# Expert layers: the second layer with stationary weights and a transposed result

## The chip, the cores and the metric

The kernel runs on one core of a Trainium2 chip. The metric is device time in microseconds (us) of one execution. The core has a matrix engine (TensorE, PE in the profile, whose weight loads are shown as PEld), a vector engine (VectorE, DVE), an engine for pointwise functions (ScalarE, ACT), a general engine (GpSimd, POOL) and an engine that issues transfers (SyncE, SP). TensorE takes one operand as stationary weights and lets the other move through; it writes only to PSUM, in eight banks of 512 float32 columns. The other engines bring results from PSUM to SBUF.

## What is computed

A block of six sublayers on x of 4 x 512 tokens with 256 features: expert layer, rotary attention, the same expert layer again, a float8 feed-forward, windowed attention, the feed-forward again. Only the expert layer is touched:

```python
gate = tokens @ gate_weight.T                 # 2048 tokens, 8 experts
top1 = argmax(gate); C = int(1.25 * T / E)    # 320 slots for each expert
h = gelu(einsum('ech,ehi->eci', dispatch_data, wi))   # 256 -> 1024
expert_out = einsum('eci,eih->ech', h, wo)            # 1024 -> 256
ans = einsum('tec,ech->th', combine_weights, expert_out)
```

It runs twice (phases moe0 and moe1) on the same weights.

## The kernel before

`moe_phase` normalises and routes the tokens, scatters them to a DRAM array of slots (320 rows for each expert), and then goes through the eight experts in order on every engine (`in_pairs`: experts 0 and 1 written out, 2 to 5 in a loop of two rounds, 6 and 7 written out). Each float32 factor is split into a high part (rounded to fp32r) and a low part (the rest), and a product is three products: high by high, and each low part by the other's high part. The engines meet by semaphores alone, and each runs its own instructions in order.

One expert e, with the lines of the profile:

- SP loads wi (256 x 1024) and wo (1024 x 256) two experts ahead, into one of two buffers (L202, L204), and the slots (L208, L210). Once the result is in `ys`, it stores it (L242, L244).
- PE, first layer (L516): eight chunks of 128 hidden features. A chunk is six matmuls, with a 128 x 128 piece of wi stationary and the 320 slots moving, into one of three banks `hp`. ACT applies gelu to each chunk (L322, to `hg`), and DVE splits it: a cast to `h_h` (L433) and a subtraction to `h_l` (L434), after which `h_split` counts up.
- PE then transposes the slots of expert e+1 (L504: six float32 transposes, for two feature halves and three slot tiles of 128, 128 and 64 rows, into the two banks `xp`). ACT copies them out as high part (`slots_hi`, L314), and DVE takes the low part (`slots_lo`, L412).
- Behind `slots_hi`, ACT makes the high parts of the next weights (`split_hi`, L308 and L309), and POOL the low parts (`split_lo`, L277 for wi and L280 for wo). PE waits for the low part of wi (`wi_lo`) ahead of the next expert's first layer and for that of wo (`wo_lo`) ahead of its second layer.
- PE, second layer (L527): for each of the eight chunks, three slot tiles of 128 (they start at 0, 128 and 192, so that the last two overlap by 64 slots) times three products: 72 matmuls with a 128 x 128 piece of `h` stationary and 256 columns of wo moving, into three banks `yp`.
- DVE copies the three banks to `ys` (L445) when `m2` has counted the end of the second layer, and only then goes on to the next expert's chunks.

In moe1 DVE also rounds the feed-forward's weights to float8 in six pieces of six instructions (`round_piece`, L89 to L95): one behind the chunks of expert 0, two behind expert 1, two behind expert 6 and one behind expert 7. They stand ahead of that expert's copies to `ys`.

Of the kernel before, what the change touches and what calls it, by code (L numbers as in the profile page):

```python
# [23 lines left out]
class Chain:  # L24
# [10 lines left out]
    def wait(self):  # L35

        self.eng.wait_ge(self.sem, self.n)
# [29 lines left out]
def in_pairs(eng, n, body):  # L67

    for i in range(2):
        body(i, 0, i)  # L70
    with eng.Fori(1, n // 2 - 1) as g:
        for j in range(2):
            body(2 * g + j, g, j)
    for i in range(n - 2, n):
        body(i, i // 2, i % 2)
# [25 lines left out]
def moe_phase(nc, sems, tag, glob, x_src, gate_weight, wi, wo, slots_dram, y_dram, prepare=None):  # L101
# [8 lines left out]
    CAP = int(1.25 * NTOK / E)  # L110
    CAP = max(CAP + CAP % 2, 4)
    KF = FF // P
    TS = [0, P, CAP - P]
    LASTW = CAP - 2 * P
    HRING = 3
    QS = 4
    QT = T // QS
    ZROWS = 4
    FILLS = E * CAP // (ZROWS * P)

    with ExitStack() as stack:
# [38 lines left out]
        hg = mem.sb("hg", [P, KF, CAP], F32)  # L160
        h_h = mem.sb("h_h", [P, KF, CAP], F32R)
        h_l = mem.sb("h_l", [P, KF, CAP], F32R)
        ys = mem.sb("ys", [P, 3, D], F32)
        ready = 0 if x_src is not None else 1
        zeros = h_l
        bank = [mem.ps(f"bank{i}", [P, 512]) for i in range(8)]
        gate_ps, rank_ps, tr_ps, gw_ps = bank[0:2], bank[4:6], bank[2:4], bank[6]
        hp, yp, xp = bank[0:3], bank[3:6], bank[6:8]

        s = {n: mem.sem(n) for n in (  # L170
            "gw_in const fill zeroed mvs rsd xn tr xev logit lm exp oh rk idx scat "
            "t_done xs_hi xs_lo w_hi wi_lo wo_lo m1 gelu h_split m2 y_sb y_out gTs round dve pool").split()}
        x_in = [mem.sem(f"x_in{q}") for q in range(QS)]
        if prepare:

# [16 lines left out]
        @block.sync  # L192
        def _(sp):
            if x_src is not None:
                xv = x_src.rearrange("b s d -> (b s) d").rearrange("(t p) d -> p t d", p=P)
                for q in range(QS):
                    sp.dma_start(X[:, q * QT:(q + 1) * QT, :], xv[:, q * QT:(q + 1) * QT, :]).then_inc(x_in[q], 16)
            if x_src is not None:
                sp.dma_start(gw[:, :], gate_weight).then_inc(s["gw_in"], 16)

            def load_weights(e, j):
                sp.dma_start(wi_raw[:, j], wi[bass.ds(e, 1)].rearrange("a (k p) f -> p (a k) f", p=P)  # L202
                             ).then_inc(w_in[j], 16)
                sp.dma_start(wo_raw[:, j], wo[bass.ds(e, 1)].rearrange("a (k p) d -> p (a k) d", p=P)  # L204
                             ).then_inc(w_in[j], 16)

            def load_slots(e, j):
                sp.dma_start(xg[:, j, 0:2, :], slots_dram[bass.ds(e * CAP, 2 * P), :]  # L208
                             .rearrange("(c p) d -> p c d", p=P)).then_inc(xg_in[j], 16)
                sp.dma_start(xg[0:LASTW, j, 2, :], slots_dram[bass.ds(e * CAP + 2 * P, LASTW), :]  # L210
                             ).then_inc(xg_in[j], 16)

            if x_src is not None:

                sp.wait_ge(s["fill"], 1)
                for q in range(FILLS):
                    sp.dma_start(slots_dram[q * ZROWS * P:(q + 1) * ZROWS * P, :]
                                 .rearrange("(p r) d -> p (r d)", r=ZROWS),
                                 f32(zeros[:, :, :]).rearrange("p k c -> p (k c)")[:, 0:ZROWS * D]
                                 ).then_inc(s["zeroed"], 16)  # L220
            load_weights(0, 0)
            load_weights(1, 1)
            sp.wait_ge(s["scat"], 16 * T)
            load_slots(0, 0)
            load_slots(1, 1)
            if prepare:
                for n in ("gate", "up"):
                    sp.dma_start(raw_weight(n), prepare[n][0].rearrange("(k p) c -> p k c", p=P)).then_inc(r_in[n], 16)

            def expert(e, g, j):  # L230
                if prepare and isinstance(e, int) and e == E - 2:
                    sp.wait_ge(r_done, 2)
                    sp.dma_start(raw_weight("down"), prepare["down"][0].rearrange("(k p) c -> p k c", p=P)
                                 ).then_inc(r_in["down"], 16)
                if not (isinstance(e, int) and e >= E - 2):
                    sp.wait_ge(s["wi_lo"], e + 1)
                    sp.wait_ge(s["wo_lo"], e + 1)
                    load_weights(e + 2, j)
                    sp.wait_ge(s["t_done"], e + 1)
                    load_slots(e + 2, j)  # L240
                sp.wait_ge(s["y_sb"], e + 1)
                sp.dma_start(y_dram[bass.ds(e * CAP, 2 * P), :].rearrange("(c p) d -> p c d", p=P),  # L242
                             ys[:, 0:2, :]).then_inc(s["y_out"], 16)
                sp.dma_start(y_dram[bass.ds(e * CAP + 2 * P, LASTW), :],  # L244
                             ys[P - LASTW:P, 2, :]).then_inc(s["y_out"], 16)

            in_pairs(sp, E, expert)
            sp.wait_ge(s["y_out"], 32 * E)
# [43 lines left out]
        def _(act):  # L292
# [24 lines left out]
            def expert(e, g, j):  # L317
                for c in range(KF):
                    n = KF * e + c
                    act.wait_ge(s["m1"], n + 1)  # L320
                    wait(act, s["h_split"], n - KF + 1)
                    nc.scalar.activation(hg[:, c, :], hp[c % HRING][:, 0:CAP], ACT.Gelu).then_inc(s["gelu"], 1)  # L322
                if not (isinstance(e, int) and e == E - 1):
                    slots_hi(e + 1)
                    split_hi(e + 1, g + j, 1 - j)

            split_hi(0, 0, 0)
            slots_hi(0)
# [3 lines left out]
        def _(dve):  # L332
# [91 lines left out]

            rounds = Chain(dve, s["round"])

            def expert(e, g, j):
                for c in range(KF):
                    n = KF * e + c
                    own.n = base + n  # L430
                    dve.wait_ge(s["gelu"], n + 1)
                    wait(dve, s["m2"], e)
                    own.link(nc.vector.tensor_copy(h_h[:, c, :], hg[:, c, :]))  # L433
                    nc.vector.tensor_tensor(h_l[:, c, :], hg[:, c, :], f32(h_h[:, c, :]),  # L434
                                            ALU.subtract).then_inc(s["h_split"], 1)
                if not (isinstance(e, int) and e == E - 1):
                    slots_lo(e + 1)
                if prepare and isinstance(e, int):
                    for i, (_, _, at) in enumerate(PIECES):
                        if at == e:  # L440
                            round_piece(i)
                dve.wait_ge(s["m2"], e + 1)
                wait(dve, s["y_out"], 32 * e)
                for i in range(3):
                    last = nc.vector.tensor_copy(ys[:, i, :], yp[i][:, 0:D])  # L445
                last.then_inc(s["y_sb"], 1)

            slots_lo(0)
            in_pairs(dve, E, expert)

        @block.tensor
        def _(pe):
# [45 lines left out]
            def transpose_slots(e, g, j):  # L498
                pe.wait_ge(xg_in[j], 32 * (g + 1))
                wait(pe, s["xs_lo"], e)  # L500
                for k in range(KD):
                    for c in range(3):
                        rows = P if c < 2 else LASTW
                        last = nc.tensor.transpose(xp[k][:, c * P:c * P + rows], xg[0:rows, j, c, k * P:(k + 1) * P],  # L504
                                                   ident[0:rows, 0:rows])
                last.then_inc(s["t_done"], 1)

            def expert(e, g, j):
                pe.wait_ge(s["xs_lo"], e + 1)
                pe.wait_ge(s["wi_lo"], e + 1)  # L510
                for c in range(KF):

                    wait(pe, s["gelu"], KF * e + c - HRING + 1 if c >= HRING else KF * e - (KF - 1 - c) % HRING)
                    steps = [(a, b, k) for a, b in ((wi_h, xs_h), (wi_h, xs_l), (wi_l, xs_h)) for k in range(KD)]
# [4 lines left out]
                if not (isinstance(e, int) and e == E - 1):  # L519
                    transpose_slots(e + 1, g + j, 1 - j)  # L520
                pe.wait_ge(s["wo_lo"], e + 1)
                wait(pe, s["y_sb"], e)
                for c in range(KF):
                    pe.wait_ge(s["h_split"], KF * e + c + 1)
                    for i, t0 in enumerate(TS):
                        for n, (a, b) in enumerate(((h_h, wo_h), (h_h, wo_l), (h_l, wo_h))):
                            last = nc.tensor.matmul(yp[i][:, 0:D], a[:, c, t0:t0 + P], b[:, j, c, :],  # L527
                                                    start=(c == 0 and n == 0), stop=(c == KF - 1 and n == 2))
                last.then_inc(s["m2"], 1)

            transpose_slots(0, 0, 0)
            in_pairs(pe, E, expert)


class Gathered:
# [1430 lines left out]
```

## Time and profile before

| | |
|---|---|
| runs | 1578.81 us median of 3 (1577.17 to 1582.18) |
| profiled execution | 1582.93 us |
| its span, first to last instruction | 1581.2 us |
| mean granted TensorE clock | 0.934 of full speed |
| busy share of the span | PE 86%, PEld 66%, DVE 60%, ACT 44%, POOL 43% |
| experts of moe0, of moe1 | 47 to 189 us, 766 to 933 us of the span |

A row of the timeline gives the start in us, the duration in us, the engine, the line, the operation, out<-in, the shape (partitions x elements) and the number of instructions; in brackets stands how long the engine was idle before, and what ended it. A row xN is N instructions in one. Matmuls are pipelined, so the spacing of their starts tells more than their durations; the profile's spans on POOL are rough.

### The profile page before, as it was taken

The page shows a single profiled execution, that of the slowest core. Times are in us where ns is not written, and L with a number is a line of the kernel's source. Part 1 is how long each engine was busy: PE and PEld are TensorE (multiplying, and loading weights), DVE is VectorE, ACT ScalarE, POOL GpSimd, SP SyncE. Part 2 cuts the span into 40 slices and gives each one's busy share as a digit, 9 for nine tenths or more (in the row PEclk, how much of TensorE's full clock was granted, in tenths as well). Part 3 has the DMA queues.
Part 4 walks back from the last instruction along what each step waited for, and adds up shares of the span by engine and source line. Part 5 has one row for each costly group of instructions (what it writes and reads, how often), then busy time and mean ns, then how long its engine had stood idle before and what let it go on. Part 6 is the DMA issues. An engine that isn't in the chain of part 4 may idle for free. (4 is left out here: it accounts for less than half of the span.)

```text
span 1581.2 us, 23486 instructions
## 1 busy us (share of the span) xinstructions
PE 1360.9 (86%) x8248; PEld 1048.4 (66%) x8284; DVE 947.0 (60%) x1817; ACT 688.5 (44%) x1547; POOL 679.6 (43%) x583
## 2 busy tenths in 40 slices
PE   5799747998997998887588948978999999999898
PEld 5799733443443443347578946757898989899777
DVE  6445476666656656655496666746556555555465
ACT  2344323544543544441333413436555555555453
POOL 5555353764754765443634626454211111112143
PEclk9999967999998999996689977989999999999999
DMA  7444120000000000003434312012000000000101
GB/s 269 141 157 148 51 67 1 0 1 1 1 0 1 1 0 1 1 1 127 152 123 157 98 34 100 1 54 67 14 1 1 1 0 0 0 2 1 64 14 41
DMA packets 51265, 74.97 MB, mean 47 GB/s; under 512 B 4032, under 2 KB 42080, under 8 KB 51168
## 3 DMA queue, kind: packets, MB, share of 16 engines
q1 hardware_dynamic: 48096, 65.30, 12.6%
q0 software_dynamic: 3072, 8.39, 1.6%
q8 instruction: 59, 0.97, 0.3%
q14 instruction: 38, 0.31, 0.1%
HBM read 57.17 MB, written 16.52 MB: 47 GB/s over the span
## 5 line engine op out<-in xcount | busy, mean ns | idle before, releaser
L919 DVE TENSOR_REDUCE gqa_M<-gqa_A_ps 128x2 f32<-128x1024 f32 x126 | 153.8, 1221 | 165.8 <-PE gqa_A_ps L1069 165.4
L818 POOL TENSOR_TENSOR gqa_PS<-gqa_PT 128x512 f32<-128x512 f32 x128 | 160.7, 1277 | 187.1 <-ACT gqa_PT L877 184.2
L877 ACT ACTIVATE gqa_PT<-gqa_S_ps 128x512 f32<-128x512 f32 x256 | 141.3, 597 | 157.2 <-PE gqa_S_ps L1079 155.6
L1314 POOL TENSOR_TENSOR win_E<-win_E,win_inverse 128x512 f32<-128x512 f32 x64 | 66.7, 1042 | 302.0 <-DVE win_inverse L1437 302.0
L1352 ACT ACTIVATE win_E<-win_S_ps,win_negmax 128x128 f32<-128x128 f32 x256 | 90.7, 366 | 128.0 <-DVE win_negmax L1433 128.0
L1090 PE MATMUL gqa_V_ps<-gqa_PT,gqa_V 128*64 128x512 f32 x512 | 132.8, 642 | 14.4 <-ACT gqa_PT L877 13.9
L277 POOL TENSOR_TENSOR moe_wi_l<-moe_wi_raw,moe_wi_h 128x2048 fp32r<-128x2048 f32 x16 | 74.1, 4634 | 133.1 <-ACT moe_wi_h L308 133.1
L527 PE MATMUL moe_bank<-moe_wo_h,moe_h_h 128*128 128x256 f32 x384 | 113.4, 295 | 18.5 <-DVE moe_h_l L434 18.5
L322 ACT ACTIVATE moe_hg<-moe_bank 128x320 f32<-128x320 f32 x128 | 56.1, 438 | 147.4 <-PE moe_bank L516 143.0
L527 PE MATMUL moe_bank<-moe_wo_l,moe_h_h 128*128 128x256 f32 x384 | 111.3, 290 | 0.0
L527 PE MATMUL moe_bank<-moe_wo_h,moe_h_l 128*128 128x256 f32 x384 | 111.2, 290 | 0.0
L1731 POOL TENSOR_TENSOR ffn_f_l<-ffn_f,ffn_f_h 128x512 fp32r<-128x512 f32 x48 | 62.3, 1299 | 86.5 <-ACT ffn_f_h L1754 86.4
L527 PEld LDWEIGHTS moe_bank<-moe_wo_h,moe_h_h 128*128 128x128 f32 x384 | 76.4, 199 | 20.2 <-DVE moe_h_l L434 12.9
L1079 PE MATMUL gqa_S_ps<-gqa_qB,gqa_ksT 50*128 50x512 f32 x256 | 75.4, 440 | 11.2 <-ACT gqa_qB L869 11.2
L1090 PEld LDWEIGHTS gqa_V_ps<-gqa_PT,gqa_V 128*64 128x64 f32 x512 | 32.6, 142 | 75.2 <-issue 52.3
L1507 PE MATMUL win_S_ps<-win_kT_h,win_qT_h 128*128 128x128 f32 x256 | 79.2, 309 | 1.5 <-DVE win_qT_l L1428 1.5
L1069 PEld LDWEIGHTS gqa_A_ps<-gqa_ksT,gqa_qA 48*128 48x128 f32 x252 | 25.2, 191 | 79.8 <-issue 79.8
L1069 PE MATMUL gqa_A_ps<-gqa_ksT,gqa_qA 48*128 48x512 f32 x252 | 66.0, 517 | 13.4 <-DVE gqa_M L919 13.4
L527 PEld LDWEIGHTS moe_bank<-moe_wo_l,moe_h_h 128*128 128x128 f32 x384 | 76.6, 199 | 0.0
L527 PEld LDWEIGHTS moe_bank<-moe_wo_h,moe_h_l 128*128 128x128 f32 x384 | 76.4, 199 | 0.0
L280 POOL TENSOR_TENSOR moe_wo_l<-moe_wo_raw,moe_wo_h 128x2048 fp32r<-128x2048 f32 x16 | 75.3, 4709 | 0.0
L434 DVE TENSOR_TENSOR moe_h_l<-moe_hg,moe_h_h 128x320 fp32r<-128x320 f32 x128 | 71.4, 558 | 4.4
(290 smaller groups left out, 3946.4 us busy)
## 6 DMA issues: line engine op xcount, KB each, us to landing
moe_wi_raw<-in_L_ffn_wi SPq DMA_DIRECT2D x16, 1024.0 KB, 5.0
moe_wo_raw<-in_L_ffn_wo SPq DMA_DIRECT2D x16, 1024.0 KB, 8.4
moe_xg<-slots SPq DMA_DIRECT2D x16, 256.0 KB, 7.6
expert_rows<-moe_ys SPq DMA_DIRECT2D x16, 256.0 KB, 2.2
slots<-moe_h_l SPq DMA_DIRECT2D x5, 512.0 KB, 9.3
all_X<-in_L_attn_x SPq DMA_DIRECT2D x4, 512.0 KB, 5.9
win_raw<-in_L_attn_Wo SPq DMA_DIRECT2D x8, 256.0 KB, 2.8
win_raw<-in_L_attn_Wq SPq DMA_DIRECT2D x6, 256.0 KB, 2.7
```

The costliest lines, as they stand in the source:

```text
L277: nc.gpsimd.tensor_tensor(wi_l[:, j], wi_raw[:, j], f32(wi_h[:, j]), ALU.subtract).then_inc(s["wi_lo"], 1)
L280: nc.gpsimd.tensor_tensor(wo_l[:, j], wo_raw[:, j], f32(wo_h[:, j]), ALU.subtract).then_inc(s["wo_lo"], 1)
L434: nc.vector.tensor_tensor(h_l[:, c, :], hg[:, c, :], f32(h_h[:, c, :]), ALU.subtract).then_inc(s["h_split"], 1)
L527: last = nc.tensor.matmul(yp[i][:, 0:D], a[:, c, t0:t0 + P], b[:, j, c, :], start=(c == 0 and n == 0), stop=(c == KF - 1 and n == 2))
L818: nc.gpsimd.tensor_tensor(PS[:, i, f, :], PT[:, f, 2 * i, :], PT[:, f, 2 * i + 1, :], ALU.add).then_inc(s["add"], 1)
L877: nc.scalar.activation(PT[:, f, k, :], S_ps[:, n % SRING, :], ACT.Exp, scale=SCALE).then_inc(s["ex"], 1)
L919: nc.vector.tensor_reduce(M[:, j, p, :], first_scores(g, j)[:, 0:2, 0:L], AX.X, ALU.max).then_inc(s["mx"], 1)
L1069: ins = nc.tensor.matmul(first_scores(g, j)[:, f, 0:L], qA[r, p % 2, j * P:(j + 1) * P], ksT[r, p // G, :], start=True, stop=True)
L1079: nc.tensor.matmul(S_ps[:, n % SRING, 0:L], ksT[r, p // G, k * P:(k + 1) * P], qB[r, p % 2, :], start=True, stop=True).then_inc(s["sT"], 1)
L1090: ins = nc.tensor.matmul(V_ps[f * DV:(f + 1) * DV, g % 2, 0:L], V[:, b % 2, k, 2 * (p // G) + f, :], PT[:, f, k, :], start=(k == 0), stop= ...
L1352: ins = nc.scalar.activation(E[:, t % 2, i, :], S_ps[:, t % 2, i, :], ACT.Exp, bias=negmax[:, t % 2, i:i + 1], scale=SCALE, accum_out=sums ...
L1507: ins = nc.tensor.matmul(out, lhs(a, k), rhs(c, k), start=(n == 0 and not accumulate), stop=accumulate or n == len(work) - 1, skip_group_c ...
```

## The change

The second layer swaps its operands: 128 x 128 pieces of wo are stationary, and all 320 slots of `h` move, as in the first layer. For each chunk that is two feature halves times three products, 48 matmuls for an expert instead of 72. The result comes out transposed (features on partitions, slots on columns), in two banks `yp`. ACT copies these to a new buffer `yt`, behind the split of the next weights. PE turns the result back with six float32 transposes of `yt` into the banks `xp`, which the slots' transposes use too; this stands between chunk 1 and chunk 2 (`BACK = 2`) of the next expert's first layer, and DVE's copies to `ys` stand at the same place in its work. For the last expert both follow at the end. The slots' transposes now also wait for `y_sb` of the expert before (the banks are shared), and the second layer waits for `yt_sb` of the expert before.

```diff
-        hp, yp, xp = bank[0:3], bank[3:6], bank[6:8]
+        hp, yp, xp = bank[0:3], bank[3:5], bank[6:8]
...
     # SP
-                             ys[P - LASTW:P, 2, :]).then_inc(s["y_out"], 16)
+                             ys[0:LASTW, 2, :]).then_inc(s["y_out"], 16)
...
     # ACT, expert(): behind slots_hi(e + 1) and split_hi(e + 1)
+                act.wait_ge(s["m2"], e + 1)
+                wait(act, s["yt_done"], e)
+                for k in range(KD):
+                    last = nc.scalar.activation(yt[:, k, :], yp[k][:, 0:CAP], ACT.Copy)
+                last.then_inc(s["yt_sb"], 1)
...
     # DVE
+            def results(e):
+                dve.wait_ge(s["yt_done"], e + 1)
+                wait(dve, s["y_out"], 32 * e)
+                nc.vector.tensor_copy(ys[:, 0:2, :], xp[0][:, :].rearrange("p (t d) -> p t d", d=D))
+                nc.vector.tensor_copy(ys[0:LASTW, 2, :], xp[1][0:LASTW, 0:D]).then_inc(s["y_sb"], 1)
             def expert(e, g, j):
                 for c in range(KF):
+                    if c == BACK and not (isinstance(e, int) and e == 0):
+                        results(e - 1)
...
-                dve.wait_ge(s["m2"], e + 1)
-                wait(dve, s["y_out"], 32 * e)
-                for i in range(3):
-                    last = nc.vector.tensor_copy(ys[:, i, :], yp[i][:, 0:D])
-                last.then_inc(s["y_sb"], 1)
...
+            results(E - 1)
     # PE
             def transpose_slots(e, g, j):
                 wait(pe, s["xs_lo"], e)
+                wait(pe, s["y_sb"], e - 1)
...
+            def transpose_results(e):
+                pe.wait_ge(s["yt_sb"], e + 1)
+                for c in range(3):
+                    rows = P if c < 2 else LASTW
+                    for k in range(KD):
+                        last = nc.tensor.transpose(xp[c // 2][0:rows, (c % 2 * KD + k) * P:(c % 2 * KD + k + 1) * P],
+                                                   yt[:, k, c * P:c * P + rows], ident[:, :])
+                last.then_inc(s["yt_done"], 1)
...
                 for c in range(KF):
+                    if c == BACK and not (isinstance(e, int) and e == 0):
+                        transpose_results(e - 1)
...
-                wait(pe, s["y_sb"], e)
+                wait(pe, s["yt_sb"], e)
                 for c in range(KF):
                     pe.wait_ge(s["h_split"], KF * e + c + 1)
-                    for i, t0 in enumerate(TS):
-                        for n, (a, b) in enumerate(((h_h, wo_h), (h_h, wo_l), (h_l, wo_h))):
-                            last = nc.tensor.matmul(yp[i][:, 0:D], a[:, c, t0:t0 + P], b[:, j, c, :],
+                    for k in range(KD):
+                        for n, (a, b) in enumerate(((wo_h, h_h), (wo_l, h_h), (wo_h, h_l))):
+                            last = nc.tensor.matmul(yp[k][:, 0:CAP], a[:, j, c, k * P:(k + 1) * P], b[:, c, :],
                                                     start=(c == 0 and n == 0), stop=(c == KF - 1 and n == 2))
                 last.then_inc(s["m2"], 1)
...
             in_pairs(pe, E, expert)
+            transpose_results(E - 1)
```

## Rows read from the trace of the kernel before

**Rows 1.** Busy time of each engine in a stretch of moe0.
```profile
core 0: us, PE busy (x) PEld busy (x) DVE busy (x) ACT busy (x) POOL busy (x), PEclk, DMA share, GB/s
69.40:170.60 101.20, 101.20 (x758) 98.35 (x757) 55.98 (x126) 47.24 (x72) 55.34 (x13) 1.00 0.43 140
```
**Rows 2.** Timeline of moe1 from expert 5's first layer to expert 6's second.
```profile
874.00 0.46 PE L516 MATMUL moe_bank<-moe_xs_h,moe_wi_h 128*128 128x320 f32 x2
...
881.04 1.16 PE L504 MATMUL moe_bank<-all_ident,moe_xg 128*128 128x128 f32 x6
...
882.13 0.39 PE L527 MATMUL moe_bank<-moe_wo_h,moe_h_h 128*128 128x256 f32 x1
...
884.88 4.63 POOL L277 TENSOR_TENSOR moe_wi_l<-moe_wi_raw,moe_wi_h 128x2048 fp32r<-128x2048 f32 x1 [7.64 <-ACT moe_wi_h L308]
...
889.46 4.64 POOL L280 TENSOR_TENSOR moe_wo_l<-moe_wo_raw,moe_wo_h 128x2048 fp32r<-128x2048 f32 x1
...
890.86 0.46 PE L516 MATMUL moe_bank<-moe_xs_h,moe_wi_h 128*128 128x320 f32 x2
...
891.16 1.08 DVE L445 COPY moe_ys<-moe_bank 128x256 f32<-128x256 f32 x3 [7.07 <-PE moe_bank L527]
...
892.42 1.87 DVE L433 CAST moe_h_h<-moe_hg 128x320 fp32r<-128x320 f32 x1 [0.17 <-ACT moe_hg L322]
...
899.67 0.49 DVE L434 TENSOR_TENSOR moe_h_l<-moe_hg,moe_h_h 128x320 fp32r<-128x320 f32 x1
```
**Rows 3.** Transposes and a PSUM read elsewhere: timeline, one line's instructions (ns min/median/max), groups.
```profile
988.23 1.03 PE L1857 MATMUL ffn_T_ps<-all_ident,ffn_xn 128*128 128x128 f32 x8
...
L1857 PE MATMUL ffn_T_ps<-all_ident,ffn_xn x64: 270/273/476, 947.7 to 1547.3; 128*128 128x128 f32 x64
...
L504 PEld LDWEIGHTS moe_bank<-all_ident,moe_xg 64*128 64x128 f32 x32 | 4.6, 142 | 6.0 <-issue 6.0
...
949.83 0.69 DVE L1804 TENSOR_TENSOR ffn_xt_l<-ffn_T_ps,ffn_xt_h 128x512 fp32r<-128x512 f32 x1 [1.20 <-ACT ffn_xt_h L1741]
```
**Rows 4.** Timeline of moe0: start of the experts, and the end.
```profile
52.73 0.44 ACT L322 ACTIVATE moe_hg<-moe_bank 128x320 f32<-128x320 f32 x1 [1.75 <-PE moe_bank L516]
...
54.33 0.44 ACT L322 ACTIVATE moe_hg<-moe_bank 128x320 f32<-128x320 f32 x1 [1.16 <-PE moe_bank L516]
...
63.55 4.62 POOL L277 TENSOR_TENSOR moe_wi_l<-moe_wi_raw,moe_wi_h 128x2048 fp32r<-128x2048 f32 x1 [12.57 <-ACT moe_wi_h L308]
...
69.52 0.46 PE L516 MATMUL moe_bank<-moe_xs_h,moe_wi_h 128*128 128x320 f32 x2
...
170.72 0.31 PE L516 MATMUL moe_bank<-moe_xs_h,moe_wi_h 128*128 128x320 f32 x1
...
186.60 1.09 DVE L445 COPY moe_ys<-moe_bank 128x256 f32<-128x256 f32 x3 [6.58 <-PE moe_bank L527]
```
**Rows 5.** Timeline of moe1, experts 0 to 3.
```profile
783.31 4.63 POOL L277 TENSOR_TENSOR moe_wi_l<-moe_wi_raw,moe_wi_h 128x2048 fp32r<-128x2048 f32 x1 [12.40 <-ACT moe_wi_h L308]
...
794.71 0.96 DVE L95 TENSOR_TENSOR ffn_gate_q<-moe_xn 128x768 fp32r<-128x768 f32 x1
...
800.39 4.70 DVE L433 CAST moe_h_h<-moe_hg 128x320 fp32r<-128x320 f32 x1
...
805.12 4.67 DVE L434 TENSOR_TENSOR moe_h_l<-moe_hg,moe_h_h 128x320 fp32r<-128x320 f32 x1
...
812.03 0.55 DVE L89 TENSOR_SCALAR moe_xn<-moe_xn 128x768 int32<-128x768 int32 x1
...
815.77 0.58 PE L516 MATMUL moe_bank<-moe_xs_h,moe_wi_h 128*128 128x320 f32 x2
...
816.86 0.56 DVE L89 TENSOR_SCALAR moe_xn<-moe_xn 128x768 int32<-128x768 int32 x1
...
840.29 0.31 PE L516 MATMUL moe_bank<-moe_xs_h,moe_wi_h 128*128 128x320 f32 x1
```
**Rows 6.** Timeline of moe1's end.
```profile
931.75 1.09 DVE L445 COPY moe_ys<-moe_bank 128x256 f32<-128x256 f32 x3 [0.97 <-PE moe_bank L527]
```

More of the change, by code:

```diff
@@ L112, in moe_phase @@
     KF = FF // P
-    TS = [0, P, CAP - P]
     LASTW = CAP - 2 * P
@@ L118, in moe_phase @@
     ZROWS = 4
+    BACK = 2
     FILLS = E * CAP // (ZROWS * P)
@@ L162, in moe_phase @@
         h_l = mem.sb("h_l", [P, KF, CAP], F32R)
+        yt = mem.sb("yt", [P, KD, CAP], F32)
         ys = mem.sb("ys", [P, 3, D], F32)
@@ L167, in moe_phase @@
         gate_ps, rank_ps, tr_ps, gw_ps = bank[0:2], bank[4:6], bank[2:4], bank[6]
-        hp, yp, xp = bank[0:3], bank[3:6], bank[6:8]
+        hp, yp, xp = bank[0:3], bank[3:5], bank[6:8]
         s = {n: mem.sem(n) for n in (
             "gw_in const fill zeroed mvs rsd xn tr xev logit lm exp oh rk idx scat "
-            "t_done xs_hi xs_lo w_hi wi_lo wo_lo m1 gelu h_split m2 y_sb y_out gTs round dve pool").split()}
+            "t_done xs_hi xs_lo w_hi wi_lo wo_lo m1 gelu h_split m2 yt_sb yt_done y_sb y_out gTs round dve pool").split()}
         x_in = [mem.sem(f"x_in{q}") for q in range(QS)]
```

## The prediction, made before the change was run

> **What bounds the kernel now.** I read the busy shares first, then the stretches, the waits and the timeline of one expert. In the steady part of moe0 TensorE is busy for all of 101.20 us at full clock [rows 1], so each expert costs what TensorE's instructions cost. The timeline gives them: first layer from 874.00 to 881.04, 7.04 us; slots' transposes to 882.13, 1.09; second layer to 890.86, 8.73. A period is 16.86 us [rows 2].
>
> Two things run close behind. First, the chain that makes the next weights hangs on the slots' transposes: POOL's subtraction for wi starts 2.75 us after the second layer does and ends at 889.51, 7.38 after it, and PE may not start the next first layer before. Today that leaves 1.35 us to spare. Second, DVE and POOL shut each other out for whole instructions: the cast at 892.42 takes 1.87 us and ends just behind POOL's second subtraction (889.46 + 4.64 = 894.10); without POOL a chunk's cast and subtraction come every 0.77 us (from 894.29 to 899.67, seven chunks) [rows 2]. In moe1 the rounding makes DVE late, and a cast and a subtraction meet POOL's two in succession and take 4.70 and 4.67 us; TensorE then waits, and expert 2's first layer starts only at 815.77, expert 3's at 840.29 [rows 5].
>
> **The second layer.** 48 matmuls of 320 moving columns are in number and shape those of the first layer, 7.04 us for 48. Its first matmul follows float32 transposes, as today, where it lasts 0.39 [rows 2]; I add 0.09 for that (an estimate). So 7.13 instead of 8.73 for 72, 1.60 us less for each expert.
>
> **Turning back.** Six transposes, four of them full. Eight full ones in a row take 1.03 us with a last duration of 0.27, so the spacing is 0.109 [rows 3]. The last two have a stationary operand of 64 columns, which no transpose here has. Below: all at 0.109, 0.65 us. Above: the slots' six, 1.09 us [rows 2], of which two are partial and their weight loads wait 6.0 us over 32 [rows 3]. I take 0.85: 0.44 for the four and about 0.2 for each partial one, since the two stand together and change the shape once, not twice. They wait for ACT's two copies of 320 columns: a gelu of that shape takes 0.44 [rows 4], two that overlap a little 0.8, and 0.2 until ACT sees the second layer's end. TensorE has chunks 0 and 1 to do meanwhile (7.04 / 4 = 1.76), so there is no wait; without that cover it would be 1.0 for each expert. ACT's next gelu isn't due before chunk 0 is through, 0.9 later, so it slips by 0.1 at most, and three banks of `hp` take that up.
>
> *A rule that speaks against this:* the Trainium skill (TensorE: Matmul & The Clock Gate, Part 4: PE-mode transpose) puts a transpose at some 275 ns in a kernel's context. By that six would take 1.65 us and TensorE's 1.60 would be used up. The trace has 0.27 as the duration of one, but 0.109 as the spacing, and it is the spacing that adds up; the sum goes by it, and the other case is a rival below.
>
> **The period after.** TensorE alone: 7.04 + 0.85 + 1.09 + 7.13 = 16.11. But the second layer is now shorter than the 7.38 us of the weight chain that starts with it. With 0.05 for the release (an estimate) the next first layer starts 7.43 after this second layer: 7.04 + 0.85 + 1.09 + 7.43 = 16.41. TensorE waits 0.30 for POOL, and 0.45 of a period's 1.60 is left.
>
> **DVE's part in the period.** The first cast now meets POOL's second subtraction from its start and ends 4.78 us after the wi subtraction's end. Then chunk 1, and the copies to `ys`: 768 columns as today in 1.09 [rows 4], or 0.69 for 512 [rows 3] and a third of 1.09 for the rest; I take 1.0. The last chunk's subtraction starts 4.78 + 5.38 + 1.0 = 11.16 after the wi subtraction's end, and the next one on POOL at 0.05 + 7.04 + 0.85 + 1.09 + 2.75 = 11.78. DVE gets by with 0.62 to spare. `y_sb` comes at 4.78 + 1.2 + 1.0 = 7.0 (chunk 0's subtraction and chunk 1 are the 1.2), and the slots' transposes that now wait for it are due at 0.05 + 7.04 + 0.85 = 7.94: no wait. The second layer's new wait, for `yt_sb` of the expert before, was met a first layer ago.
>
> **moe0.** Expert 1's first layer starts when POOL ends, 63.55 + 4.62 + 0.05 = 68.22, instead of 69.52. Six periods of 16.41 bring expert 7's to 166.7 instead of 170.72 [rows 4]. From there to the end of the second layer 7.04 + 0.85 + 7.13 = 15.0, and 0.2 until it is seen: 181.9. The tail gets longer: ACT's copies 0.8, transposes with their drain 1.2, DVE's copies 1.0, where DVE's alone took 1.09 and ended at 187.69. New end 184.9, gain 2.8.
>
> **moe1, experts 0 to 3.** Expert 0's second layer starts 2.75 ahead of POOL's 783.31, at 780.56; POOL releases expert 1 at 788.0, whose first layer and transposes end at 795.9. The slots' transposes now wait for DVE, which ends rounding at 795.67 [rows 5], does two chunks (1.54) and the copies (1.0): 798.2. Second layer from 799.3, POOL from 802.1. DVE's last subtraction comes up at 798.2 + 5 x 0.77 and a cast of 0.3 = 802.4, just too late: it is shut out until 807.1 (802.1 + 4.63, and its own length), where today a cast and a subtraction are. TensorE needs it at 805.5, waits 1.6 us, and finishes; expert 2 starts at 808.0 instead of 815.77. Then the two rounding pieces of 4.83 each (812.03 to 816.86 [rows 5]); the first instruction waits for POOL's second subtraction (to 811.7), so they end at 821.0; two chunks and the copies: 823.5. TensorE has waited since 815.9 and comes back slow, as after its long wait at moe0's start, where a chunk takes 1.60 (52.73 to 54.33 [rows 4]) instead of 0.88, the mark of TensorE at 1.2 instead of 2.4 GHz. I reckon with transposes to 825.4 (1.9 instead of 1.09), one and a half slow chunks and the rest at 0.88: the second layer ends at 833.4. By then DVE is through its chunks ahead of POOL. Expert 3 starts at 833.4 instead of 840.29, gain 6.9.
>
> **moe1, the rest.** Four periods at 0.45 less: 8.7 ahead at expert 7 (899.0). Behind expert 6 two rounding instructions are shut out by POOL, as today, and two pieces end at 912.5. Expert 7's second layer waits for its first chunk until 913.3: I reckon with three slow chunks and five at 0.88, to 922.5; then 0.2 + 0.8 + 1.2 + 1.0: 925.8 instead of 932.84 [rows 6]. The last piece hides beside it, to 924.4. Gain 7.0.
>
> **Sum.** 2.8 + 7.0 = 9.8 us less than the profiled execution's 1582.93, or 1573.1. That execution was 4.1 above the median of the runs, so against 1578.81 I forecast 1569. SP stores each expert's rows some 7 us into the next one, and behind that store stand the loads for two experts on; ACT needs these more than a period later, so I cost that at nothing (a load that came late would move ACT's split, and with it the weight chain, one for one). What follows each phase moves as a whole.
>
> **Rivals.**
> - *DVE loses its race with POOL (slower).* If DVE's last cast of an expert comes after POOL's start, which takes 0.97 us more than I reckon (copies of 2.0, say), cast and subtraction are each shut out for a POOL instruction, as at 800.39. The last chunk's split comes 2.75 + 4.63 + 4.64 + 0.3 = 12.3 after the second layer's start, its matmuls are slow (1.60), and the next expert starts at 13.9 instead of 7.43. That expert isn't disturbed, as POOL is done early, so it hits every second: three in moe0, two in moe1, 5 x 6.5 = 32 us: 1601. For: the margin is small, and moe1 shows the thing. Against: three copies from PSUM at 891.16 take their usual 1.08 while POOL runs, where the cast behind them is shut out [rows 2]. Chance 0.08.
> - *Only the subtraction is lost* (0.62 to 0.97 late): it ends at 7.38 + 0.3, the chunk's matmuls 0.88 later, 8.6 instead of 7.43: 1.2 at each of five, 6: 1575. Chance 0.10.
> - *Transposes at 0.27 apart:* 1.64 instead of 0.85, 0.8 more at each of 13 places where they are on the path (six periods, the last expert and the tail of moe0; four periods and the tail of moe1), 10.3: 1579, no change. Against: the spacing of 0.109 [rows 3]. Chance 0.06.
> - *More than forecast:* transposes at 0.65 (13 x 0.2 = 2.6), POOL releasing as much sooner as its rough spans allow (0.3 in ten periods, 3), and DVE getting its subtraction in at 802.4 (0.7): 1562.7. Chance 0.11.
>
> **Chances and range.** My forecast has 0.65, with its own range from 1564 (a share of the last rival) to 1574 (transposes of 1.09: 13 x 0.24 = 3.1; at 802.1 cast and subtraction both shut out, which costs 1.2 by expert 3, as DVE's rounding then sets the time anyway). The range over the cases is 1562 to 1580 and leaves out the first rival. 0.3% is 4.7 us, about what a measurement here tells from no change: faster means below 1574.1. That is the forecast but for its upper edge, and the last rival: 0.72. Same: the second and third rivals and that edge, 0.18. Slower: the first, and something of the third: 0.10.
>
> **What would show it.** Right: second-layer matmuls spaced by 0.147, six transposes in 0.65 to 1.09, periods of 16.4 in which TensorE waits 0.3 for POOL's wi subtraction (L277), DVE's last subtraction just ahead of POOL, and expert 2 of moe1 starting some 8 us earlier. Wrong: L434 with durations above 4 us in moe0, waits of the slots' transposes for `ys` in steady experts, or periods at 16.1 (POOL not in the way) or above 16.9.

## The result, and the profile after

The changed kernel takes 1574.44 us (median of 19 runs, 1570.9 to 1582.49), the kernel before, run beside it, 1579.84 (19 runs): ratio 0.9967, interval 0.9953 to 0.998. So 5.2 us are gained (3.2 to 7.4), where 9.8 were forecast. The profiled execution of the changed kernel took 1573.56 us, with a span of 1571.8 and a granted clock of 0.934, as before.

Split into stretches, the span shows where the forecast holds and where it doesn't. A phase is counted from the start of POOL's first wi subtraction to the last store of its expert rows, "between" lies from there to the second phase's first subtraction, and "rest" from its last store to the end:

| us | head | moe0 | between | moe1 | rest | span |
|---|---|---|---|---|---|---|
| before | 42.03 | 146.11 | 573.79 | 171.37 | 647.90 | 1581.2 |
| after | 41.42 | 142.95 | 573.40 | 164.81 | 649.22 | 1571.8 |
| difference | -0.61 | -3.16 | -0.39 | -6.56 | +1.32 | -9.4 |

The two expert phases gain 3.16 + 6.56 = 9.7 us in this pair of profiles, and the forecast was 2.8 + 7.0 = 9.8. What follows them is not the same as before, though the change doesn't touch it.

**The expert phases.** First a window over six periods of moe0, with the columns of [rows 1]:

```profile
62.40:161.40 99.00, 97.08 (x650) 92.67 (x649) 60.42 (x119) 51.96 (x86) 55.24 (x12) 1.00 0.44 143
```

TensorE is no longer busy throughout: it lacks 1.92 us in six periods at full clock, and 99.00 / 6 = 16.5 is the new period, against 16.86 in [rows 2]. The timeline of one period in moe0 tells who holds it up (start, duration, engine, line; in brackets the idle time before, and what ended it):

```profile
83.84 0.55 PE L538 MATMUL moe_bank<-moe_xs_h,moe_wi_h 128*128 128x320 f32 x2 [0.45 <-POOL moe_wi_l L278]
...
85.70 0.82 PE L524 MATMUL moe_bank<-all_ident,moe_yt 128*128 128x128 f32 x6
86.27 0.54 PE L538 MATMUL moe_bank<-moe_xs_h,moe_wi_h 128*128 128x320 f32 x2
...
91.63 1.15 PE L515 MATMUL moe_bank<-all_ident,moe_xg 128*128 128x128 f32 x6
92.72 0.42 PE L549 MATMUL moe_bank<-moe_h_h,moe_wo_h 128*128 128x320 f32 x1
...
95.47 4.64 POOL L278 TENSOR_TENSOR moe_wi_l<-moe_wi_raw,moe_wi_h 128x2048 fp32r<-128x2048 f32 x1 [7.32 <-ACT moe_wi_h L309]
...
100.35 0.55 PE L538 MATMUL moe_bank<-moe_xs_h,moe_wi_h 128*128 128x320 f32 x2 [0.33 <-POOL moe_wi_l L278]
```

Read it as a sum. From the first layer's start to the slots' transposes 7.79 (83.84 to 91.63), which is the 7.04 of [rows 2] and 0.75 for the result's transposes; 1.09 for the slots' (to 92.72), as before; then 2.75 until POOL starts (95.47), its 4.64, and 0.24 until TensorE goes on (100.35). That makes 16.51, and POOL sets it. The second layer's own matmuls follow each other at 0.15 us:

```profile
76.34 0.30 PE L549 MATMUL moe_bank<-moe_h_h,moe_wo_l 128*128 128x320 f32 x1
76.48 0.31 PE L549 MATMUL moe_bank<-moe_h_l,moe_wo_h 128*128 128x320 f32 x1
76.63 0.31 PE L549 MATMUL moe_bank<-moe_h_h,moe_wo_h 128*128 128x320 f32 x1
```

DVE in the same phase: a cast shut out while POOL works, the two copies of the turned result, and the last chunk's subtraction.

```profile
68.86 3.03 DVE L447 CAST moe_h_h<-moe_hg 128x320 fp32r<-128x320 f32 x1 [7.33 <-ACT moe_hg L323]
...
73.09 0.69 DVE L436 COPY moe_ys<-moe_bank 128x512 f32<-128x512 f32 x1
73.70 0.41 DVE L437 COPY moe_ys<-moe_bank 64x256 f32<-64x256 f32 x1
...
78.19 0.49 DVE L448 TENSOR_TENSOR moe_h_l<-moe_hg,moe_h_h 128x320 fp32r<-128x320 f32 x1
```

The last subtraction starts at 78.19, and POOL's next one at 78.94: DVE wins its race by 0.75 us.

In moe1 the experts that the rounding disturbs, and the end, which answer to [rows 5, 6] (this phase starts 4.16 us earlier in the span than before, 757.77 against 761.93 by POOL's first subtraction):

```profile
794.09 1.53 PE L515 MATMUL moe_bank<-all_ident,moe_xg 128*128 128x128 f32 x6 [2.26 <-DVE moe_ys L437]
795.55 0.63 PE L549 MATMUL moe_bank<-moe_h_h,moe_wo_h 128*128 128x320 f32 x1
...
798.02 0.49 DVE L448 TENSOR_TENSOR moe_h_l<-moe_hg,moe_h_h 128x320 fp32r<-128x320 f32 x1
...
798.38 4.64 POOL L278 TENSOR_TENSOR moe_wi_l<-moe_wi_raw,moe_wi_h 128x2048 fp32r<-128x2048 f32 x1 [9.29 <-ACT moe_wi_h L309]
...
803.79 0.46 PE L538 MATMUL moe_bank<-moe_xs_h,moe_wi_h 128*128 128x320 f32 x2
...
819.34 1.87 PE L515 MATMUL moe_bank<-all_ident,moe_xg 128*128 128x128 f32 x6 [7.69 <-DVE moe_ys L437]
821.14 0.63 PE L549 MATMUL moe_bank<-moe_h_h,moe_wo_h 128*128 128x320 f32 x1
...
830.15 0.46 PE L538 MATMUL moe_bank<-moe_xs_h,moe_wi_h 128*128 128x320 f32 x2
...
910.41 0.61 PE L549 MATMUL moe_bank<-moe_h_h,moe_wo_h 128*128 128x320 f32 x1 [6.60 <-DVE moe_h_l L448]
...
921.71 0.41 DVE L437 COPY moe_ys<-moe_bank 64x256 f32<-64x256 f32 x1
```

**What came back later.** The windowed attention, some 300 us before the end, runs its middle sequences as a loop of two rounds on each engine (`Fori(1, n_batch - 1)`). At the start of the second round TensorE waits in the changed kernel, and the profile finds nothing it waits for ("issue"). The waits of this stretch (engine, tile, line, releaser: us in total, times, longest):

```profile
PE win_S_ps L1524 <- issue: 1.7, 1, 1.7
PE win_C_ps L1530 <- issue: 0.7, 1, 0.7
```

Twenty us of it as a window, in the kernel after:

```profile
1259.30:1279.30 20.00, 17.58 (x102) 15.61 (x100) 6.84 (x14) 8.04 (x25) 2.08 (x2) 0.83 0.02 4
```

and the same place in the kernel before, where the waits show no row at all:

```profile
1270.00:1290.00 20.00, 20.00 (x137) 17.96 (x139) 11.32 (x21) 9.62 (x29) 2.81 (x3) 1.00 0.00 0
```

TensorE does 102 matmuls instead of 137, and 35 of 137 in 20 us are 5.1 us. 2.4 of them are the two waits. The other 2.7 are clock, as shorter windows of the kernel after show:

```profile
1266.00:1268.00 2.00, 0.32 (x4) 0.12 (x2) 0.69 (x1) 0.60 (x1) 0.00 (x0) 1.00 0.00 0
1268.00:1270.00 2.00, 2.00 (x14) 1.97 (x14) 0.05 (x1) 0.00 (x0) 0.00 (x0) 0.76 0.04 8
1270.00:1272.00 2.00, 1.27 (x7) 1.18 (x7) 0.81 (x2) 1.04 (x7) 0.00 (x0) 0.50 0.00 0
1272.00:1274.00 2.00, 2.00 (x6) 1.61 (x6) 0.87 (x2) 0.95 (x5) 1.04 (x1) 0.50 0.00 0
...
1276.00:1278.00 2.00, 2.00 (x16) 1.82 (x15) 0.16 (x1) 0.60 (x1) 0.00 (x0) 1.00 0.03 8
```

Behind the first wait the granted clock (the third column from the end) falls from 1.00 to 0.50, from 2.4 to 1.2 GHz, and comes back some 6 us later; six matmuls fill a window of 2 us (from 1272) where sixteen do at full clock (from 1276). The third part of the profile's page has the cause. A row is a queue, its packets, MB and share. Of after:

```profile
q8 instruction: 66, 1.08, 0.3%
```

and of before:

```profile
q8 instruction: 59, 0.97, 0.3%
```

That is the queue that brings instructions, 16.4 KB a packet (1.08 MB by 66). The program has become shorter, and yet more of it is fetched: something is fetched twice.

The trace also tells when. In 100 us of the loop's second round, from 1277 to 1377 us, the kernel before moves nothing by DMA at all, instructions included:

```profile
DMA packets 0, 0.00 MB, mean 0 GB/s; under 512 B 0, under 2 KB 0, under 8 KB 0
```

and in the same stretch of the kernel after, from 1264 to 1364 us, the instruction queue alone has

```profile
q8 instruction: 8, 0.13, 0.6%
```

So the loop's second round is what is fetched twice.

### The profile page after: what moved, and what is told of

It is laid out like the page before. It is cut to its first block and busy times, and to the rows that moved or that the text cites. A ratio compares the mean times of both kernels' runs of the same rounds, so it can differ in the third digit from the quotient of the medians.

```text
span 1571.8 us, 22976 instructions
## 1 busy us (share of the span) xinstructions
PE 1349.9 (86%) x7996; PEld 1033.3 (66%) x7996; DVE 946.0 (60%) x1801; ACT 700.6 (45%) x1579; POOL 678.6 (43%) x583
## 3 DMA queue, kind: packets, MB, share of 16 engines
q8 instruction: 66, 1.08, 0.3%
## 5 line engine op out<-in xcount | busy, mean ns | idle before, releaser
L1113 PE MATMUL gqa_V_ps<-gqa_PT,gqa_V 128*64 128x512 f32 x512 | 132.9, 642 | 14.6 <-ACT gqa_PT L900 14.1
L447 DVE CAST moe_h_h<-moe_hg 128x320 fp32r<-128x320 f32 x128 | 67.7, 529 | 78.0 <-ACT moe_hg L323 77.7
L549 PE MATMUL moe_bank<-moe_h_h,moe_wo_h 128*128 128x320 f32 x256 | 82.9, 324 | 6.6 <-DVE moe_h_l L448 6.6
L549 PE MATMUL moe_bank<-moe_h_h,moe_wo_l 128*128 128x320 f32 x256 | 81.0, 316 | 0.0
L549 PE MATMUL moe_bank<-moe_h_l,moe_wo_h 128*128 128x320 f32 x256 | 80.9, 316 | 0.0
L1460 DVE RECIPROCAL win_inverse<-win_sums 128x4 f32<-128x4 f32 x64 | 11.4, 178 | 102.5 <-ACT win_E L1375 102.5
L1530 PE MATMUL win_S_ps<-win_kT_h,win_qT_l 128*128 128x128 f32 x256 | 70.6, 276 | 0.0
L1530 PE MATMUL win_S_ps<-win_kT_l,win_qT_h 128*128 128x128 f32 x256 | 70.5, 276 | 0.0
```

The source lines that it names most:

```text
L549: last = nc.tensor.matmul(yp[k][:, 0:CAP], a[:, j, c, k * P:(k + 1) * P], b[:, c, :], start=(c == 0 and n == 0), stop=(c == KF - 1 and n = ...
L1113: ins = nc.tensor.matmul(V_ps[f * DV:(f + 1) * DV, g % 2, 0:L], V[:, b % 2, k, 2 * (p // G) + f, :], PT[:, f, k, :], start=(k == 0), stop= ...
L1530: ins = nc.tensor.matmul(out, lhs(a, k), rhs(c, k), start=(n == 0 and not accumulate), stop=accumulate or n == len(work) - 1, skip_group_c ...
```

## The experiments

**The same two kernels again.** First it had to be told whether the phases' times are those of the kernels or of single executions. The two kernels were profiled once more, unchanged.

> The kernel before, unchanged, for a second profile. Its first profiled execution (1582.93 us) lay above the median of its runs, and the change's gain read off the two profiles was 9.4 us where the timed runs gave about 5. Theory A (the rounding phase varies from run to run in the kernel before: DVE and POOL meet in another way): moe1, from the start of POOL's first wi subtraction to the last store's issue, is shorter than the 170.9 us of the first profile by some 2 to 5 us; moe0 the same 145.7. Theory B (the gain is real in both expert phases and is lost elsewhere): moe1 again 170.9 within 0.5.

> The changed kernel, unchanged, for a second profile. The first had 142.5 us for moe0 and 164.4 for moe1, from the start of POOL's first wi subtraction to the last store's issue. Theory A (the kernel before varies): both the same within 0.5. Theory C (the changed kernel's rounding phase varies upwards, and the first profile was a lucky one): moe1 some 2 to 5 us longer. Theory B (lost elsewhere): both the same, and the stretches outside the expert phases longer than in the kernel before.

Measured, in one execution of each: 1580.94 and 1575.82 us. moe0 takes 146.48 and 143.30, moe1 171.22 and 164.86, each within 0.4 us of the first profiles. The gain of the phases is real: 3.2 and 6.4 here. The instruction packets are 59 and 66 again, and the two waits on issue (1.2 and 1.1 us) are there in the changed kernel alone. This time the clock stays at 1.00 behind them, and the loop costs 2.4 us instead of 5.2.

**Both kernels without the rounding.** Rounding is what makes moe1 irregular; in both kernels it is reduced to one copy, so that the float8 weights go unrounded and this part of the computation is left out.

```
-  round_to_float8(...)
+  nc.vector.tensor_copy(dst[:, k, :], src[:, k, :]).then_inc(r_done, 1)
```

> The kernel before with each of the six float8 rounding pieces in moe1 cut to one copy: the feed-forward's weights stay unrounded, and DVE has no long work beside the experts. moe1 should then take what moe0 takes, 145.7 us instead of 170.9 in the first profile. Theory B and C: the time is 25 us below the kernel before, some 1555. Theory A: the typical kernel before loses less to the rounding than its profile shows, so it is 20 to 23 below, some 1558.

> The changed kernel with the same cut of the rounding. Only the steady gain of both expert phases is left: by the profile of moe0 2.7 to 3.2 us for a phase, so 5.4 to 6.3 below the same cut of the kernel before, by theories A and C. Theory B (a loss elsewhere of some 4 us): only 1.5 to 2.5 below it. Against the uncut changed kernel (moe1 164.4, cut 142.5): 22 us less by A and B, some 25 by C.

Measured against the kernel before: 0.9832 (0.9807 to 0.9857) and 0.9827 (0.9801 to 0.9853), 1553.27 and 1554.12 us. Between the two there is no difference clear of the noise, although moe0 is 1.3 us shorter with the change and moe1 2.4. (That moe0 gains 1.3 here and 3.2 in the first profiles is scatter ahead of the steady experts: the step from POOL's first wi subtraction to its second takes 20.5 to 21.9 us in the profiles of the kernel before and 21.1 to 22.0 in those of the changed one, and here it was 20.55 and 22.01. The six steady periods behind it take 101.2 us without the change and 98.9 with it, as in the first profiles.) What takes the gain back lies behind: the rest is 644.43 us without the change and 651.17 with it. Of these 6.7 us 3.7 lie at the loop's turn, and 2.2 in the last stretch of some 100 us, which scatters (98.7 to 102.1 over all profiles). Again there are 59 packets without and 66 with, and the waits on issue (1.2 and 1.1) with the change alone. So the loss needs neither the rounding nor the races of DVE and POOL that it brings.

**Moving the loop.** If the place of the loop in TensorE's program decides whether its second round is fetched again, then instructions that do nothing, put anywhere ahead of it, can remove the loss from the changed kernel, and bring it to the kernel before. Increments of a semaphore on which nobody waits are such instructions. They stand where TensorE waits for the first slots anyway:

```
+  for _ in range(64):          # 128 in after_pad256, 45 in before_pad90
+      pe.sem_inc(s["pad"], 1)
   transpose_slots(0, 0, 0)
   in_pairs(pe, E, expert)
```

Each phase has them, so 128, 256 and 90 in all.

> The changed kernel with 64 increments of an unused semaphore in TensorE's program, in each expert phase just where TensorE waits some 13 us for the first slots. Nothing else. Theory D (the change shortens TensorE's program, the windowed attention's loop comes to lie otherwise in it, and its second round has to be fetched again, 2.4 to 5.2 us with TensorE idle): the instruction queue is back from 66 packets to 59, no idle TensorE without a releaser at the loop's turn, the stretch behind the experts back to 648 from 649 to 651, and the time 9 us below the kernel before (0.994) instead of 5. Theory N (the stall is noise or has another cause): as the changed kernel, 0.9967.

Measured: 0.9931 (0.9908 to 0.9954), 1571.72 us. The packets of its page:

```profile
q8 instruction: 58, 0.95, 0.2%
```

No wait on issue is left in the attention, and the rest takes 645.81 us instead of 649.22. The ratio now has room for the gain that was forecast: 0.0069 of 1583.41 is 10.9 us (7.3 to 14.6). (Its profile shows 576.60 us between the phases, 3.2 more than after's: the granted clock was 0.75 and 0.74 in the two windows from 370 to 390 us of its span, against 0.91 and 0.92. Stretches that no change touches differ by a few us in this way, and a single profile's span proves little.)

> The control: the same with 128 increments for each phase, 256 in all, which moves the loop by about one whole packet of instructions, so that it lies in the packets as in the changed kernel. Theory D: 66 packets and the stall again, time as the changed kernel (0.9967). If what helps is the padding itself (a later start, an engine spread in time) and not the place: as with 128 increments, 0.994.

Measured: 1.0014 (0.9996 to 1.0032). The wait is back, with 67 packets:

```profile
PE win_S_ps L1526 <- issue: 1.6, 1, 1.6
PE win_C_ps L1532 <- issue: 1.0, 1, 1.0
```

As a control of the time it is flawed. 128 increments take longer than TensorE's wait for the slots, so the phases themselves became longer (148.17 and 171.29):

```profile
PE moe_bank L515 <- issue: 19.0, 1, 19.0
```

where the version with 64 still waits for the slots' load:

```profile
PE moe_bank L515 <- DMA moe_xg<-slots: 13.8, 1, 13.8
```

That the loss returns with more padding stands; what padding costs when it is free can be told from the 64 alone.

> The reverse: the kernel before with 45 increments in each expert phase, 90 in all, which moves its loop to the place in the packets that the changed kernel's has. Theory D: 66 packets instead of 59, TensorE idle without a releaser at the loop's turn, and 2.4 to 5.2 us more, 1.0015 to 1.0033. Theory N: no difference, 1.000.

Measured: 1.0022 (1.0007 to 1.0037), 1585.78 us. The kernel before, with nothing but 90 idle instructions, has 68 packets and the loss:

```profile
PE win_S_ps L1509 <- issue: 1.6, 1, 1.6
PE win_S_ps L1503 <- issue: 1.4, 1, 1.4
```

and its rest takes 654.27 us instead of 647.90.

**ScalarE's order.** POOL sets the new period, and its wi subtraction waits for ScalarE's high part of wi, which stands behind the two copies of the next slots. Taken ahead of them, it lets POOL start sooner:

```
-  slots_hi(e + 1)
-  split_hi(e + 1, g + j, 1 - j)      # wi, wo
+  split_hi(e + 1, g + j, 1 - j)      # wi
+  slots_hi(e + 1)
+  split_hi_wo(1 - j)
```

> The changed kernel with 128 increments as above, and ACT's high part of the next wi made ahead of the slots' high part instead of behind it, so that POOL's subtraction for wi starts some 1.2 us earlier. The forecast says that a period is set by POOL's chain and not by TensorE: 16.1 instead of 16.5 us, some 2.5 us less in moe0 and 1.6 in moe1, 4 below the kernel with 128 increments (0.9915 of the kernel before). Rival (TensorE or something else sets the period): as that kernel. Second rival (POOL's earlier start meets DVE's last subtraction, which had 0.6 us to spare): L434's counterpart with durations above 4 us in moe0 and a time above it.

Measured: 0.9921 (0.9899 to 0.9942), 1569.25 us. moe0 falls from 143.10 to 139.84, more than expected, but moe1, expected to fall by 1.6, rises from 164.77 to 168.47: the second rival came about, in moe1 and not in moe0. The undisturbed periods there are shorter too (POOL's starts 859.42, 875.34, 891.59: 16.1 on average), but the earlier POOL now beats DVE at expert 3, and a subtraction and a cast are shut out one after the other, as in [rows 5]:

```profile
817.51 4.82 DVE L452 TENSOR_TENSOR moe_h_l<-moe_hg,moe_h_h 128x320 fp32r<-128x320 f32 x1
822.25 4.63 DVE L451 CAST moe_h_h<-moe_hg 128x320 fp32r<-128x320 f32 x1
```

**The new order in moe0 alone, with and without the padding.** This takes what works of the last one, and repeats the test of the loop's place on another pair of kernels.

> The version with 64 idle semaphore increments ahead of TensorE's expert work in each phase, and ScalarE's high part of wi taken ahead of the slots' high parts in the first expert phase only (the second keeps the order of the changed kernel, since with the new order there expert 3 lost its race with the rounding and the phase came out at 168.47 us). Expected: first phase 139.8 us, second 164.8 us, no wait of the windowed attention for instructions, 58 instruction packets; 3.3 us less than the padded version with the old order, whose ratio to the kernel before was 0.9931: ratio 0.991. If the first phase's gain is given back somewhere behind it, as the one with the new order in both phases suggested (0.9921), the ratio is 0.992 to 0.993.

> The same without the idle increments: TensorE's own program is then that of the changed kernel, instruction for instruction. Theory D (the place of the windowed attention's loop in TensorE's program decides whether its second round is fetched again): 66 instruction packets, waits for nothing but issue of 1 to 2 us on the scores' first fill and on the values at about 290 us before the end, 2.4 to 5.2 us lost there, first phase 139.8, second 164.8; ratio 0.9945. Rival (the increments helped in another way, or the difference between the padded and the plain version was chance): no such wait or packets, and a ratio equal to that of the padded one, 0.991.

Measured: 0.9903 (0.988 to 0.9925) and 0.9934 (0.991 to 0.9957); 1565.55 and 1570.56 us. The phases take 140.31 and 164.78 with the padding, 139.05 and 165.18 without. The padded one has 58 packets and no wait on issue in the attention; the plain one has 66, and

```profile
PE win_S_ps L1531 <- issue: 1.7, 1, 1.7
PE win_C_ps L1537 <- issue: 1.2, 1, 1.2
```

128 instructions that do nothing make the kernel 5.0 us faster by the medians. The intervals of the two ratios overlap by little; the packets and waits don't. The padded version is the fastest of all, 15.6 us below the kernel before.

**The profiles taken together.** In all of them the loss in the loop (the step between the same POOL instructions ahead of its turn and behind it, against the kernel before) goes with the instruction packets:

| kernel | packets | loss, us | loop's first instruction, in its block of 256 |
|---|---|---|---|
| before, again, without rounding | 59 | none | 220 |
| after, again, without rounding | 66 | 5.2, 2.4, 3.7 | 44 |
| after, 128 more (and with both new orders) | 58 | none | 172 |
| after, new order in moe0, none more | 66 | 4.3 | 44 |
| after, 256 more | 67 | 4.0 | 44 |
| before, 90 more | 68 | 4.8 | 54 |

The step itself, from the start of the 32nd to that of the 34th of the 64 multiplications by which POOL makes `win_E`, takes 14.4 us in each of the six profiles without the packets, and 16.8 to 19.6 in the six with them; the 30 steps of this instruction behind it take 189.9 to 190.1 us in all twelve. So what differs is the turn of the loop, and nothing else in its second round or behind it up to there. The loss is the two waits (2.3 to 3.0 us together) and, in five of the six profiles, the granted clock behind them, whose lowest windows of 2 us have 0.50 to 0.56; in the sixth it stayed at 1.00, and the loss is 2.4.

The last column is counted from the first of TensorE's instructions of the program, a matmul as two (its weight load and itself); that the packets begin there isn't shown, so the column tells the shifts between the kernels and not the true place in a packet. The loop's body has 1636. The Trainium skill (Runtime: NRT & Kernel Launch, Instruction fetch mechanics) says that an engine's instructions come in blocks of 16 KiB, 256 instructions, that TensorE's store holds 2048, and that a taken branch to a target outside the current window of two pages must fetch the target's page by DMA before the engine goes on. The size of a packet (16.4 KB) agrees, and so does the stall of the kernels with the loss. The window of two pages doesn't: in the kernel before, a loop of 6.4 blocks took its branch back without any fetch, and the measurement decides. 128 and 256 more differ by just half a block, and the loss goes and comes. The eight packets between 58 and 66 are a loop of 1636 instructions (6.4 blocks) fetched once more, block by block. At which place exactly the loop stops fitting isn't settled: the good places are 172 and 220, the bad ones 44 and 54, and no other place was run.

## Why the prediction was nearly right inside the phases and wrong for the kernel

**The step that failed** is "What follows each phase moves as a whole". It was taken for granted for stretches that the change doesn't touch. The change takes 24 matmuls and adds none but six transposes for each expert, so TensorE's program becomes shorter (18 matmuls are 36 instructions, 432 for the twelve experts that are written out in the two phases, and that takes 220 to 44 in the table), all that follows moves against the blocks in which instructions are fetched, and the attention's loop is fetched a second time. That costs 2.4 to 5.2 us of the 9.8. The phases themselves gain 2.5 + 6.4 = 8.9 us as the mean of all profiles with the same phase (four of each kernel for moe0, three for moe1, with the 64 and the 45 idle instructions among them, which fit into a wait), so the forecast for them was 0.9 too high; 8.9 less 2.4 to 5.2 leaves 3.7 to 6.5, and 5.2 were measured. With the loop moved by 128 idle instructions the ratio is 0.9931, 10.9 us (7.3 to 14.6), which bears the forecast for the phases out in the measured time as far as its interval goes.

**The rest, step by step.**
- *The second layer.* Spacing 0.15 in the rows at 76.34, as forecast from 7.04 for 48.
- *Turning back, 0.85 (0.65 to 1.09).* Measured 0.75 in the period above, and some 0.1 of this is the first matmuls after a wait (0.55 instead of 0.46): near the lower bound, with no wait for ACT's copies. The 64-column transposes needn't more than the full ones. The some 275 ns for a transpose (the Trainium skill, TensorE: Matmul & The Clock Gate, Part 4: PE-mode transpose, for bf16) agree with the durations here, 270 to 328 ns over all 96 in float32:

```profile
L524 PE MATMUL moe_bank<-all_ident,moe_yt x96: 270/272/328, 69.1 to 920.8; 128*128 128x128 f32 x64, 128*64 128x128 f32 x32
```

 but six in a row cost 0.75 us, not 1.65; the third rival fell with that.
- *The period, 16.41.* Measured 16.5. Two terms were off and nearly cancel: 0.10 less for the transposes, 0.20 more for the release by POOL (0.24 instead of 0.05). That POOL becomes the bound, and TensorE waits 0.3 for it, was right: the waits put down to POOL are 0.33 to 0.45. The transposes stand ahead of POOL's subtraction in this sum, so their 0.10 did shorten the period; the release took it back twice over. Six steady periods, from POOL's second subtraction to its last, gained 2.26 us (101.19 to 98.93), where 2.7 were forecast. "More than forecast" fails by the same term: its transposes came half true, and it had POOL releasing sooner, not later.
- *DVE's race.* Won by 0.75 (forecast 0.62), so neither of the rivals by which DVE loses came about. In moe1 the last subtraction of expert 1 was forecast to come 0.3 too late, and it came through with 0.36 to spare (798.02 before 798.38).
- *moe0.* 3.2 gained in this pair of profiles instead of 2.8: 2.26 in the steady periods, and 0.45 each ahead of them and at the end. The part ahead scatters by more than that (20.5 to 22.0 over both kernels), so that the sum came out above the forecast is in part luck; the mean over the profiles is 2.5. Expert 1 starts 1.0 us earlier than forecast (67.23 for 68.22; 0.6 of it because the phase starts earlier), and the tail's end at 183.92 is as much ahead of 184.9.
- *moe1.* Less the 4.16 by which the phase starts earlier, the forecast was: slots' transposes of expert 2 at 794.0 (measured 794.09), expert 2 at 803.8 (803.79), the transposes of expert 3 at 819.3 (819.34), expert 3 at 829.2 (830.15), the last copy's end at 921.6 (922.12). Expert 2's time came out for another reason than forecast in part: TensorE didn't wait 1.6 for DVE, but its second layer took 8.24 at a lower clock (0.83 granted from 794.00 to 804.00); so the time of expert 2, as forecast to 0.04, is luck in part. Behind the long wait TensorE was slow for longer than forecast, 9.0 for a second layer instead of 8.0, at a granted clock of 0.71 in

```profile
819.00:830.00 11.00, 10.66 (x53) 9.80 (x54) 5.46 (x15) 4.36 (x4) 6.11 (x2) 0.71 0.77 248
```

 and that made expert 3 0.9 late; 0.5 of it are left at the end, and moe1 gained that much less than the 7.0.

What isn't explained: without the loss in its loop, the rest took 3.9 us less in the first profile of the changed kernel than in that of the kernel before (647.90 - 649.22 + 5.2). Of this 3.6 lie in the first half of the windowed attention, from POOL's first multiplication for `win_E` to the 32nd (208.7 and 205.1 us). It doesn't go with the change: the same stretch took 205.2 in the kernel before without rounding and 208.5 in the changed kernel with 128 more. Single profiles of stretches that no change touches scatter by such amounts: with TensorE's program the same as before, it took 647.90, 648.11 and 644.43, and the stretch between the phases 573.79, 571.41 and 573.40.

## What to carry to other kernels

When a change shortens or lengthens an engine's program, a loop behind it may come to be fetched again when it turns. Compare the packets of the instruction queue and the waits on "issue" in the phases that were not touched, before a lost gain is looked for in the phase that was; some idle instructions, where the engine waits anyway, were a test and a cure here. And when one engine's part of a period is cut, the chain that ran close behind it sets the new period (0.35 of 1.60 us were kept here), so look at once for what lets that chain start sooner: ScalarE's other order gave 3 us more in moe0, but it lost a race in moe1, so it has to be tried phase by phase.

## What the runs showed of the hardware

- A loop of 1636 TensorE instructions ran twice with no second fetch when it began at instruction 172 or 220 of a block of 256, and was fetched again, eight packets of 16.4 KB, when it began at 44 or 54. The cost was 2.3 to 3.0 us of waiting and up to 5.2 in all, since in five of six profiles the granted clock also fell behind the first wait or the second (in the changed kernel to 0.50, from 2.4 to 1.2 GHz, for some 6 us); in the sixth it stayed at 1.00. The places are counted from the program's first instruction.
- 64 idle semaphore increments fit into 13.8 us of waiting; 128 took 19.0, so about 0.15 us each.
- From the end of POOL's subtraction to the matmul that waits for it 0.23 to 0.25 us pass in the changed kernel's profile, with POOL's spans as rough as they are.
